# Weights for the partial expert chunks: repeated over partitions by DMA through DRAM instead of by matmuls

## What was changed

The six spreading matmuls of the rests and their selection matrix go. The route weights are laid out by expert, turned to 16 rows by four more transposes ahead of the last but one unit, and copied from PSUM to SBUF by VectorE. The sync engine's queue writes the rows (32 KB) to a DRAM tensor, waits, and reads them back in three DMAs, each row repeated over 42 partitions (1,376 KB in all: 336 pieces of 4 KB). `weight_rest` takes its weights from SBUF, once all three have landed. Two semaphores of the attention are merged into one.

```diff
         pick = sb("pick", [P, NE, P], F32R)
-        pick_rest = sb("pick_rest", [P, 2 * RESTS, PER_REST * REST], F32R)
         spread_w = sb("spread_w", [P, NE, COLS])
         summed = s2
+        weight_rows = shared_f[0:2 * NE, 0:COLS]
+        rest_w = sb("rest_w", [P, 2 * RESTS, COLS])
+        def spread_source(s, first, end):
+            return rows_dram[first:end, s * COLS:(s + 1) * COLS].unsqueeze(0).to_broadcast([HALF, end - first, COLS])
+        def rest_source(j):
+            chunks = RESTS if j < NE - PER_REST * (RESTS - 1) else RESTS - 1
+            return rows_dram.rearrange("(n j) c -> j n c", j=PER_REST)[j, 0:chunks].unsqueeze(0).to_broadcast([REST, chunks, 2 * COLS])
+        def rest_target(j):
+            chunks = RESTS if j < NE - PER_REST * (RESTS - 1) else RESTS - 1
+            return rest_w[REST * j:REST * j + REST, 0:2 * chunks, :].rearrange("q (n s) c -> q n (s c)", s=2)
         total = k2
...
             sp.dma_start(down_w[:, :], pack_e).then_inc(sem("down_w_loaded"), 16)
+            sp.wait_ge(sem("weight_rows_made"), 1)
+            sp.dma_start(rows_dram[0:NE].rearrange("e (s c) -> (e s) c", s=2), weight_rows).then_inc(sem("rows_written"), 16)
+            sp.wait_ge(sem("rows_written"), 16)
+            for j in range(PER_REST):
+                sp.dma_start(rest_target(j), rest_source(j)).then_inc(sem("rests_spread"), 16)
             rows = out.rearrange("(s u p) n d -> s (p n) u d", s=2, p=2)
...
+            def weights_to_rows():
+                pe.wait_ge(sem("router_help"), 6)
+                pe.wait_ge(sem("logits_read"), 1)
+                for u in range(4):
+                    t = tp(PS[0:2 * NE, LOGITS_BANK, u * P:(u + 1) * P],
+                           small["weights"][:, 2 * u:2 * u + 2, :].rearrange("q t e -> q (t e)"), ident)
+                t.then_inc(sem("routes_turned"), 1)
             def two_products_of(bank, v, ch, kind, tokens, g):
...
                     router_products()
+                if n == len(UNITS) - 2:
+                    weights_to_rows()
                 if n >= 3:
...
             pe.wait_ge(sem("masks_made"), 3)
+            pe.wait_ge(sem("weight_rows_made"), 1)
             pe.wait_ge(sem("rest_hh_ready"), 5)
...
             expert_up(3)
-            pe.wait_ge(sem("routes_out"), 7)
-            spread_rests(0, 0)
-            spread_rests(1, 1)
-            pe.wait_ge(sem("late_weighted"), 2)
-            spread_rests(2, 2)
             sum_down(1)
...
             expert_up(5)
-            pe.wait_ge(sem("rest_weighted"), 3)
-            spread_rests(3, 0)
-            spread_rests(4, 1)
-            spread_rests(5, 2)
             sum_down(3)
...
                         .then_inc(sem("router_silu"), 1)
-            act.wait_ge(sem("routes_turned"), 1)
+            act.wait_ge(sem("routes_turned"), 2)
             f(route_rows[:, :], PS[:, ROUTED_BANK, :], ACT.Copy).then_inc(sem("route_rows_made"), 1)
...
             g_.tensor_tensor(bias_parts[:, 1], bias[:, :], bias_parts[:, 0].bitcast(F32), ALU.subtract).then_inc(sem("bias_step"), 1)
-            g_.tensor_copy(pick_rest[:, :, :].rearrange("k t (n j) -> k (t n) j", n=PER_REST),
-                           c("pick_rest").unsqueeze(2).to_broadcast([P, 2 * RESTS * PER_REST, REST]))
             g_.tensor_copy(pick[:, :, :].rearrange("k e (s d) -> k e s d", d=D),
...
             pool.wait_ge(routed, 13)
-            pair("weights", "chosen", spread("rtotal"), ALU.mult).then_inc(helped, 1)
-            routes = small["weights"][:, :, :].rearrange("q (u s) e -> q u (s e)", s=2)
+            by_expert = small["weights"][:, :, :].rearrange("q t e -> q (t e)").rearrange("q (u e s) -> q u e s", u=4, s=2)
+            g_.tensor_tensor(by_expert.rearrange("q u e s -> q u s e"), small["chosen"][:, :, :].rearrange("q (u s) e -> q u s e", s=2),
+                             few["rtotal"][:, :].rearrange("q (u s) -> q u s", s=2).unsqueeze(3).to_broadcast([P, 4, 2, NE]),
+                             ALU.mult).then_inc(helped, 1)
+            routes = small["weights"][:, :, :].rearrange("q (u t) e -> q u (t e)", t=2)
             pool.wait_ge(helped, 6)
...
                 used = REST * len(experts_of(t // 2))
-                ve.wait_ge(sem("rests_spread"), t + 1)
+                ve.wait_ge(sem("rests_spread"), 16 * PER_REST)
                 mine = rest_hh[0:used, t // 2, :, t % 2]
-                v.tensor_tensor(mine, PS[0:used, REST_SPREAD_BANK[t], :].rearrange("q (g t) -> q g t", g=2), mine, ALU.mult)\
+                v.tensor_tensor(mine, rest_w[0:used, t, :].rearrange("q (g t) -> q g t", g=2), mine, ALU.mult)\
                     .then_inc(sem("rest_weighted"), 1)
+            ve.wait_ge(sem("routes_turned"), 1)
+            v.tensor_copy(weight_rows, PS[0:2 * NE, LOGITS_BANK, :]).then_inc(sem("weight_rows_made"), 1)
             rest_products(11)
```

More of the change, by code:

```diff
@@ L68 @@
               fq=P, fq_turned=P, fk=P, fk_turned=P, fv=2 * FKV * FHD, fo=P, router=2 * NE, rope_cos=N, rope_sin=N,
-              causal=2 * N, fhead_mask=FH // 2, rank=NE, ln1=1, pick=2 * NE, pick_rest=2 * RESTS * PER_REST)
+              causal=2 * N, fhead_mask=FH // 2, rank=NE, ln1=1, pick=2 * NE)
 PACK_D = dict(up=2 * CH * P)
@@ L85, in columns, with build @@
     raise KeyError(name)
-def build(nc, x0, x0_last, x1, pack_a, pack_b, pack_c, pack_d, pack_e, out):
+def build(nc, x0, x0_last, x1, pack_a, pack_b, pack_c, pack_d, pack_e, rows_dram, out):
     with ExitStack() as ctx:
@@ L272, in build @@
         SPREAD_BANK = {0: 5, 1: 4, 7: 7, 6: 6, 2: 5, 3: 7, 4: 6, 5: 4}
-        REST_SPREAD_BANK = (4, 7, 5, 4, 7, 5)
         REST_BANKS = (2, 3)
@@ L769, in spread_routes @@
                     .then_inc(sem("routes_spread"), 1)
[L771 to L774, removed]
             def turn_total(g):
@@ L1367, in shift2 @@
                 ve.wait_ge(sem("att2_scores"), g + 1)
-                v.reduce_max(s2_top[:, ts], rows, AX).then_inc(sem("att2_top"), 1)
-                ve.wait_ge(sem("att2_top"), g + 1)
+                v.reduce_max(s2_top[:, ts], rows, AX).then_inc(sem("att2_step"), 1)
+                ve.wait_ge(sem("att2_step"), 2 * g + 1)
                 v.tensor_tensor(tiles(s2_shift)[:, ts], rows, s2_top[:, ts].unsqueeze(2).to_broadcast([P, 4, N]),
@@ L1388, in divide2 @@
                 ve.wait_ge(sem("att2_mixed"), g + 1)
-                v.reciprocal(r, mixed2[:, :, :, D]).then_inc(sem("att2_recip"), 1)
-                ve.wait_ge(sem("att2_recip"), g + 1)
+                v.reciprocal(r, mixed2[:, :, :, D]).then_inc(sem("att2_step"), 1)
+                ve.wait_ge(sem("att2_step"), 2 * g + 2)
                 v.tensor_tensor(by_block(o2, g), mixed2[:, :, :, 0:D], r.unsqueeze(3).to_broadcast([P, 2, 2, D]),
@@ L1665, in layouts @@
     wk = w("L0_ffn_wk").reshape(FKV, FHD, D)[[h // (FH // FKV) for h in range(FH)]]
-    spread_row, rest_col = np.arange(P)[:, None], np.arange(2 * RESTS * PER_REST)[None, :]
+    spread_row = np.arange(P)[:, None]
     causal = np.where(n[:, None] >= n[None, :], 0.0, -1e30).astype(np.float32)
@@ L1680, in layouts @@
         rank=row(np.arange(NE, 0, -1).astype(np.float32)), ln1=col(w("L0_ffn_ln1_w")),
-        pick=((spread_row % NE == np.arange(2 * NE)[None, :] // 2) & (spread_row // NE % 2 == np.arange(2 * NE)[None, :] % 2)).astype(np.float32),
-        pick_rest=((spread_row % NE == rest_col // (2 * PER_REST) * PER_REST + rest_col % PER_REST)
-                   & (spread_row // NE % 2 == rest_col // PER_REST % 2)).astype(np.float32)))
+        pick=(spread_row % (2 * NE) == np.arange(2 * NE)[None, :]).astype(np.float32)))
     up = np.zeros((CH, 2, P, D), np.float32)
@@ L1712 @@
         args.append(nc.dram_tensor(name + "_dram", arr.shape, mybir.dt.from_np(arr.dtype), kind="ExternalInput").ap())
+    args.append(nc.dram_tensor("rows_dram", (NE + 1, 2 * COLS), F32, kind="Internal").ap())
     args.append(nc.dram_tensor("out_dram", (B, N, D), F32, kind="ExternalOutput").ap())
```

## What the kernel has to compute

```python
probs = softmax(flat @ router_w.T)
tp, ti = top_k(probs, 2)
tp = tp / (sum(tp) + 1e-9)
weights = sum(tp[..., None] * one_hot(ti, 8), axis=1)
for e in range(8):
    hh = silu(flat @ w1[e].T) * (flat @ w3[e].T)
    out = out + weights[:, e:e + 1] * (hh @ w2[e].T)
return x + out
```

## Where the time went without the edit

| what | value |
|---|---|
| time, median of 3 runs | 115.3 us (114.99 to 115.39) |
| the profiled execution | 114.53 us, span 112.7 us, granted TensorE clock 0.989 |
| busy share of the span | PE 90%, DVE 64%, ACT 53%, POOL 37% |
| chain that ended last, by engine | PE 75%, DVE 10%, ACT 9% |
| chain, matmuls of the last nine units | from 78.15 us, 7.97 us for nine |
| last step of the route weights on POOL | 83.65 to 83.94 us |
| rest weighting (DVE, from PSUM) | six of 512 columns, 0.68 us each |
| DVE, 256 columns, a product from SBUF alone and one from PSUM | 0.424 us, 0.424 us |
| DMA, input loads | 381 to 444 GB/s in the slices that are full |
| DMA, a store of 64 KB, issue to landing | 1.8 us |

### One profiled run, no edit

The page is one execution under the profiler, slowest core; times in us unless marked ns, Lnnn a source line. Parts: engine busy times, 40 slices in busy tenths (PEclk is TensorE's granted clock), DMA queues, the critical chain, the costliest instruction groups (busy, mean ns, idle before and its releaser), DMA issues.

```text
span 112.7 us, 2274 instructions
## 1 busy us (share of the span) xinstructions
PE 101.6 (90%) x911; PEld 64.0 (57%) x911; DVE 71.9 (64%) x151; ACT 60.0 (53%) x112; POOL 41.6 (37%) x70
## 2 busy tenths in 40 slices
PE   5998989999999999998879889999999999999910
PEld 2345447376677735464568666678887364463500
DVE  0002418598997744695679975379536886999481
ACT  5005364976534845846497658556998548000040
POOL 7500035853899910004442073030342429900000
PEclk9999999999999999999999999999999999999995
DMA  3999995000000000000000000000000000000003
GB/s 95 391 381 419 444 412 204 0 0 0 0 6 0 3 0 9 0 0 0 0 6 0 0 0 6 0 0 0 9 0 0 0 0 0 6 0 0 0 0 93
DMA packets 2826, 7.00 MB, mean 62 GB/s; under 512 B 1280, under 2 KB 1408, under 8 KB 2688
## 3 DMA queue, kind: packets, MB, share of 16 engines
q1 hardware_dynamic: 2272, 6.73, 15.3%
q10 hardware_dynamic: 544, 0.13, 0.5%
HBM read 6.60 MB, written 0.26 MB: 61 GB/s over the span
## 4 chain that ended last, share of the span: by engine, by line
PE 75%; DVE 10%; ACT 9%; issue 2%; POOL 1%; ACTq 0%; DVEq 0%; POOLq 0%
PE PS L706 19%; PE PS L747 7%; PE PS L344 6%; PE PS L411 5%; PE PS L422 4%; PE PS L378 4%; PE PS L326 4%; PE PS L596 4%; PE PS L368 3%; PE PS L436 3%; PE PS L761 2%; ACT shared_f L870 2%; DVE shifted L1291 1%; PE PS L657 1%; PE PS L393 1%
## 5 line engine op out<-in xcount | busy, mean ns | idle before, releaser
L706 PE MATMUL PS<-xf,up_w 64*128 64x256 f32 x128 | 15.4, 386 | 0.2 <-DVE attended L1445 0.2
L706 PEld LDWEIGHTS PS<-xf,up_w 64*128 64x128 f32 x128 | 11.9, 186 | 2.2 <-issue 1.0
L856 ACT ACT_TABLE_LOAD x9 | 11.5, 1283 | 0.9 <-PEq L1708 0.7
L1539 DVE TENSOR_TENSOR shared_h<-PS,shared_h 128x1024 f32<-128x1024 f32 x8 | 9.6, 1222 | 2.0 <-PE PS L706 1.9
L1289 DVE TENSOR_REDUCE top<-PS 128x8 f32<-128x512 f32 x12 | 8.3, 688 | 2.3 <-PE PS L411 1.9
L1291 DVE TENSOR_TENSOR shifted<-PS,top 128x512 f32<-128x512 f32 x12 | 8.3, 691 | 0.4
L1198 POOL TENSOR_TENSOR shared_x<-xf,spread_w 128x512 f32<-128x512 f32 x5 | 6.3, 1284 | 6.0 <-ACT spread_w L1051 6.0
L1036 ACT ACTIVATE shared_h<-PS 128x1024 f32<-128x1024 f32 x8 | 7.7, 1035 | 0.8 <-PE PS L706 0.8
L1144 POOL TENSOR_SCALAR up_w<-up_w,pack_a_sb 128x896 f32<-128x896 f32 (+1 forms) x3 | 7.9, 2637 | 0.0
L747 PE MATMUL PS<-shared_h,down_w 128*64 128x512 f32 x32 | 7.7, 605 | 0.0
L929 ACT ACTIVATE probs<-PS 128x512 f32<-128x512 f32 x8 | 4.8, 597 | 5.2 <-PE PS L422 5.1
(11 more groups left out here) (199 smaller groups left out, 205.3 us busy)
## 6 DMA issues: line engine op xcount, KB each, us to landing
shared_x<-x_dram SPq DMA_DIRECT2D x3, 512.0 KB, 7.0
up_w<-pack_d_dram SPq DMA_DIRECT2D x1, 1408.0 KB, 11.2
shared_x<-x_dram SPq DMA_DIRECT2D x2, 576.0 KB, 4.1
pack_c_sb<-pack_c_dram SPq DMA_DIRECT2D x1, 800.5 KB, 12.6
shared_x<-x_last_dram SPq DMA_DIRECT2D x2, 288.0 KB, 5.1
pack_b_sb<-pack_b_dram SPq DMA_DIRECT2D x1, 455.0 KB, 8.4
down_w<-pack_e_dram SPq DMA_DIRECT2D x1, 352.0 KB, 13.0
pack_a_sb<-pack_a_dram SPq DMA_DIRECT2D x1, 162.0 KB, 5.3
```

What stands on the lines that cost most here:

```text
L706: t = mm(PS[:, bank + s, v * HC:(v + 1) * HC], up_w[r, at:at + P], tokens[r, g * HC:(g + 1) * HC], start=True, stop=True)
L856: f(table_use[:, :], const(1.0), func)
L1539: v.tensor_tensor(expert_hh(e), PS[:, EXPERT_BANK[e]:EXPERT_BANK[e] + 2, :].rearrange("q s (g t) -> q s g t", g=2), expert_hh(e), ALU.mult ...
```

## Measured

The edit hardly moved the run time (+0.45%).

| | before | after |
|---|---|---|
| time, median of 22 runs each | 115.09 us | 115.68 us |
| ratio, 95% interval | | 1.0045 (1.0025 to 1.0066) |
| span of the profiled execution | 112.7 us | 113.6 us |

The kernel became slower by 0.45%: the means of the 22 runs differ by 0.52 us, the medians by 0.59. The forecast was 115.2 us, about 0.05 us less than before, and most likely no change; 115.68 us still lies in its range of 114.7 to 116.0 us. Medians are over all runs of a kernel and ratios leave out the slow ones, which are one of the 35 of the kernel before that the experiments are compared with and two of the 12 without GpSimd's sum (115.2 us without these two).

The account below looks back on a forecast made before the run. TensorE was taken as the chain, with VectorE close behind: 0.59 us of transposes minus 0.84 us of matmuls gives -0.25 us, of which VectorE lets through about -0.05 us; predicted 115.2 us, range 114.7 to 116.0 us.

Parts of the forecast that it names:

- TensorE's gain: On TensorE's chain: two visits of three spreading matmuls removed, 0.42 us each, 0.84 us together, against the added transposes.
- the gain on TensorE alone: TensorE's balance without VectorE: 0.59 us added minus 0.84 us removed, -0.25 us.
- The copies through DRAM: Weight rows written and read back at 400 GB/s: in place by about 94 us, needed at 98.8 us.
- The transposes: Four added before the last but one unit: 0.59 us on TensorE's chain, without waiting for weights, but paid in full.
- VectorE's operations keep their lengths: VectorE's stretch to the last weighting: operands from SBUF cost the same, 0.42 us at 256 columns; end moves to 104.92 us.
- the stretch was called gapless: VectorE works without a gap from 95.96 us until the last weighting ends at 104.33 us; it starts 0.59 us later.
- The room behind VectorE: Product needing the last weighting: today 105.03 us, 104.78 by TensorE alone, held by VectorE to about 105.0 us.
- The rival in the forecast: Repeated reads well under half load rate land near 100.3 us, stall VectorE 1.5 us: 116.8 us; slower overall 0.27.

## Looking back

### Why the prediction was wrong

**The main cause.** The change made the kernel 0.52 us slower in the mean (medians 115.09 and 115.68 us, ratio 1.0045, 1.0025 to 1.0066) because it moved the limit of the last stage from TensorE to VectorE: four added transposes push VectorE's work on the experts and the rests back by 0.73 us, the first weighting of the rests loses another 0.33 us to GpSimd, and the 0.84 us of spreading matmuls taken from TensorE lie beside VectorE's work, which they do not shorten: with three of the six weightings left out, TensorE's gain shows and the end comes 0.09 us earlier than before. All times here count from the first of the 14 units to the second addition of the totals (VectorE's later addition behind the sum of the rests, 5.8 to 5.9 us ahead of the end), since the input loading ahead of it differs by up to half a microsecond between profiles.

| kernel | old route transposes | last weighting ends | second addition of totals |
|---|---|---|---|
| before | 15.06 | 33.27 | 35.80 |
| changed | 15.79 | 34.20 | 36.32 |
| changed, without the added transposes | 15.06 | 33.45 | 35.57 |
| changed, without the DRAM copies | 15.80 | 34.21 | 36.32 |
| changed, without GpSimd's sum | 15.80 | 33.86 | 35.98 |
| changed, without three weightings | 15.80 | 33.59 | 35.71 |

(us after the first unit, from each profile's chain of waits and VectorE timeline)

In the five changed kernels the second addition follows the end of the last weighting (VectorE's sixth product of a rest with its weights) by 2.11 to 2.12 us, so the weighting sets it, or just meets it. Before, it followed by 2.53 us: VectorE had 0.41 us to spare. The last weighting now ends 0.93 us later, and 0.93 - 0.41 = 0.52 us is the whole loss.

**What held.** That TensorE's gain would not come through because VectorE stands behind it was foreseen, and it is what happened. So was, in its direction, the gain on TensorE alone: with three weightings less on VectorE the end came 0.09 us earlier than before, forecast 0.25, the difference being nearly all the price of the transposes. The copies through DRAM were forecast to land in time, and did: without them the kernel took 115.66 us, the same.

**Three terms were mis-sized**, and with them the sign: the sum gave 0.05 us less, and 0.52 us more came. That the time still fell into the forecast range of 114.7 to 116.0 us is owed to the width of the range.

1. *The transposes.* They were priced at 0.59 us after four others of the same form. They took 0.73 us: 0.54 for themselves and about 0.2 for cutting a run of units in two, which the forecast left out. In both kernels the first unit behind another product takes 1.06 us on the chain and each further one 0.86 (before: 1.06 us for a run of one unit, 1.93 for two, 7.97 for nine), and the transposes make one more unit the first of its run. Leaving them out gave back the 0.73 us exactly (15.79 to 15.06).

2. *VectorE's operations keep their lengths.* The forecast took the price of operands in SBUF from rows of 256 columns (0.424 us either way), which run with no GpSimd instruction beside them or with a power of eight columns. That holds for five of the six weightings (0.68 us), but the first runs beside GpSimd's sum of two products and took 1.01 us; with that sum left out it took 0.68. Before, its weights came from PSUM, and the same overlap of 0.46 us cost nothing. The Trainium skill says why to expect this ("SBUF — State Buffer", section "Who interferes with whom"): a VectorE instruction with two SBUF inputs contends with a GpSimd instruction that reads SBUF, and one with at most one SBUF input, outside VectorE's two-port modes, does not. This overlap agrees with both halves. A row of the kernel before does not agree with the first: beside a GpSimd power of eight columns (55.33 to 56.97 us) a VectorE product of two SBUF operands at 56.51 us took the usual 0.42 us. Another row there could have warned of it: 0.94 us for a product of 128 columns at 37.46 us, with both operands in SBUF, beside a GpSimd product of 896 columns, where a copy of that size takes 0.28. The price on the path is 0.20 us and not 0.33, since VectorE had before lost 0.14 us just behind these weightings, where it took up the next expert product at 100.19 us, right after the unit of TensorE that it needs (99.01 + 1.13 = 100.14 us): the stretch was called gapless and was not quite.

3. *The room behind VectorE.* The forecast put the product that needs the last weighting at 105.03 us, a third of the way through its block, and so 0.70 us behind the end of the weighting, of which it left about 0.06 us for the handover. Measured by what follows the last weighting once it is the limit, the room was 0.41 us. Two things make up the difference. The forecast took the start of the block from the chain of waits (104.16 us); TensorE's timeline has its first products at 103.99 us and those that need the last weighting at 104.85, so 0.52 us behind the weighting's end at 104.33. And the handover takes 0.11 us, not 0.06: in the changed kernel the weighting ends at 105.62 us, the weight load and the two products that waited start at 105.67, and this pair takes 0.44 us where a pair without a wait takes 0.39. That leaves 0.52 - 0.11 = 0.41 us.

Together: forecast -0.05 us; the transposes 0.14 more, the weighting 0.20 more, the room with its handover 0.23 less; that gives +0.52.

**The rival in the forecast**, repeated reads of the same rows so slow that VectorE stalls, was wrong in its consequence but not in its direction: the reads ran at 151 to 169 GB/s in the slices of the profile, against 378 to 450 for the loads, and ended by 96.5 us where 94 was forecast and 99.3 needed.

### What to carry to other kernels

Work taken from the busiest engine counts only up to the room of the engine that runs beside it; read that room from the last thing that engine hands over, with the handover (wait, weight load) in it, before the gain is added up. Work added ahead of such a stretch counts in full, so 0.84 us taken out inside the stretch did not pay for 0.73 us put in front of it. And when an operand moves from PSUM to SBUF, look at what GpSimd does in the same microsecond: here 0.68 us became 1.01.

### What the runs showed of the hardware

- A 126 x 512 product on VectorE took 0.68 us with one operand in PSUM beside a GpSimd sum that reads SBUF, and 1.01 us with both in SBUF beside the same sum; alone it took 0.68 us either way. Beside a GpSimd power of eight columns a product of 256 columns with both operands in SBUF took its usual 0.42 us.
- Reads of 32 KB of DRAM repeated 42 times into SBUF (1,344 KB of 1,024 bytes, or 1.38 MB) ran at 151 to 169 GB/s, less than half of the rate of the input loads. Whether the repetition, the shape or the split over DMA engines does this was not tried. They slowed no engine: with and without them the stretch measured 36.32 us. The Trainium skill says that DMA and engines do not contend in SBUF ("SBUF — State Buffer", section "Who interferes with whom"), and the trace agrees.
- The first unit of eight matmuls behind another kind of product took 1.06 us on the chain and each further one 0.86, in both kernels; the granted clock was 1.00, at its upper level of 2.4 GHz, in the windows from 78 to 97 us in both kernels.
